# Expert, squared-ReLU and last-layer up-projections with the weights as TensorE's standing operand

## Chip, cores and metric

One Trainium2 chip, eight cores, the same program on each. A core works on its own 8 sequences of 10 tokens, so on T = 80 tokens; no core talks to another. The metric is the device time in microseconds of the slowest core. The time before is the median of three runs.

## What is computed

The model has four layers at width D = 512. Each has attention and a feed-forward part that adds to the residual. Layer 0 has one more attention before a mixture of experts. The three feed-forward parts that the change touches, cut to what matters:

```python
# layer 0: 8 experts, each 352 wide, top 2 of them weighted
eg = einsum('td,eid->eti', tok, wg);  eu = einsum('td,eid->eti', tok, wu)
eo = einsum('eti,edi->etd', silu(eg) * eu, wd)
moe_out = einsum('te,etd->td', combine, eo)
# layer 1: 2048 wide, weights quantised to int5 in blocks of 64, the best of 16 scales per block
h = maximum(x @ q(w_fc).T, 0);  out = (h * h) @ q(w_proj).T
# layer 2: 2048 wide, ternary weights (its structure is not touched)
# layer 3: 1408 wide, a scale for each hidden unit
g = (x @ gate_w.T) * gate_s;  u = (x @ up_w.T) * up_s
out = ((silu(g) * u) @ down_w.T) * down_s
```

## The kernel before, in words

Two programs are interleaved on every engine. One is the network itself, the list `steps`. The other, `quant`, quantises the weights of layers 1 and 2 while the network runs. A generator yields between the pieces of either, and the table `ORDER` says for PE, ACT and DVE how many pieces of the one run before the other takes its turn. The engines then work strictly in that written order.

**The quantiser.** Layer 1's weights are eight jobs of 128x2048 values. Each job tries 16 scales, which makes 128 candidates. A candidate is one `Place` on ACT (L1399, 2048 columns), eight fp8 matmuls on PE in two halves (L1427 and L1434; the first candidate of a job has four f32 ones, L1424, in place of L1427), two squares on ACT (L1452, 1024 columns each) and one sum on DVE (L1471). Between jobs DVE and ACT do a few more passes over 2048 columns, and PE turns the result (L1540). A half of PE's banks can only be written again after ACT has squared it. Twelve ternary jobs for layer 2 follow, mostly on DVE (L1644 to L1711).

**A feed-forward part** (`mlp`, classes `Up`, `HidTurn`, `Down`) runs over chunks of the hidden width: 352 for the experts (one chunk is one expert), 512 in layer 1, 352 in layer 3. For a chunk:

- `Up.pe` (L1059): the turned tokens xT (128x80 for each of KC = 4 depth chunks) are the standing operand, and the weights of the slab, 352 or 512 columns, move. The result lies as tokens x hidden, 80 partitions.
- `Up.late_act`: tanh of half the gate (L1075, L1069), or ReLU (L1073). `Up.late_dve`: the products that make silu(g) * u (L1099, L1109, the second with the expert's share as a number per partition), or the square (L1097). Layer 3 first multiplies by its two scales from 80 copies of each row (L1086, L1089).
- `HidTurn`: PE turns the hidden chunk in pieces of 128 (L1135), ACT copies it into hidT (L1144, L1145).
- `Down.pe` (L1185): hidT stands, the down weights move, 512 columns, summed over all chunks in one bank.

In f32, each matmul of the code is two MATMUL instructions with a weight load each in the trace. A transpose is one.

`Combine` works out the experts' shares on DVE; before the change only DVE reads them. Weights arrive through five slab buffers, loaded by SP in program order (L1970); a load waits until the slab five before has been read.

Of the kernel before, what the change touches and what calls it, by code (L numbers as in the profile page):

```python
# [25 lines left out]
P = 128  # L26
# [3 lines left out]
T = SPT * SEQ  # L30
# [19 lines left out]
    ],  # L50
    "act": [
# [5 lines left out]
    ],  # L57
    "dve": [
# [14 lines left out]
L3_I, L3_CHUNK = 1408, 352  # L73
# [68 lines left out]
def build(nc, ins, out):  # L142
    with ExitStack() as ctx:
# [10 lines left out]
        rows = [sb(f"rows{i}", [T, D]) for i in range(3)]  # L154
        row_out = [sb(f"row_out{i}", [T, D]) for i in range(2)]
        row_tmp = [sb(f"row_tmp{i}", [T, D]) for i in range(2)]
# [4 lines left out]
        masked = [sb(f"masked{i}", [T, 4, T]) for i in range(2)]  # L161
# [30 lines left out]
        l3_scales = [w_nat[0][0:T, 0:L3_I], w_nat[1][0:T, 0:L3_I]]  # L192
        hid_g = [w_nat[2][0:T, i * L3_CHUNK:(i + 1) * L3_CHUNK] for i in range(2)]
        hid_u = [w_nat[2][0:T, i * L3_CHUNK:(i + 1) * L3_CHUNK] for i in (2, 3)]
# [3 lines left out]
        for n, a in ATTN.items():  # L198
# [14 lines left out]
        up_banks, more_up_banks = Ring(banks[0:2]), Ring([banks[i] for i in (0, 1, 4, 5)])  # L213
        hid_rings = {"moe": Ring([banks[2]]), "relu2": Ring([banks[2], banks[4]]), "silu_rms": Ring([banks[2]]),
                     "scaled": Ring([banks[2], banks[6]])}
# [35 lines left out]
        routed = signal("routed")  # L251
        upped = signal("upped")
        gated = signal("gated")
        hid_scaled = signal("hid_scaled")
        hid_done = signal("hid_done")
        hid_turned = signal("hid_turned")
        hid_copied = signal("hid_copied")
# [1838 lines left out]
```

## Time and profile before

| | |
|---|---|
| median of 3 runs | 848.75 us (847.48 to 860.61) |
| profiled execution | 848.84 us |
| span of its slowest core, core 7 | 847.0 us |
| spans of the eight cores | 843.1 to 847.0 us |
| busy: PE, DVE, ACT | 664.9, 693.5, 619.0 us |
| experts | about 385 to 528 us |
| int5 quantiser's end | about 580 us |
| feed-forward of layer 1 | 603 to 650 us |
| feed-forward of layer 3 | 811 to 845 us |

A span runs from the first instruction to the last; the time of the execution has 1.8 us more around it. Busy time is the union of an engine's instructions as recorded, and records of instructions that follow each other closely overlap, so where a cost in a dense stream is wanted, the distance between starts is read.

### The profile page before, as it was taken

The page shows a single profiled execution, that of the slowest core. Times are in us where ns is not written, and L with a number is a line of the kernel's source. Part 1 is how long each engine was busy: PE and PEld are TensorE (multiplying, and loading weights), DVE is VectorE, ACT ScalarE, POOL GpSimd, SP SyncE. Part 2 cuts the span into 40 slices and gives each one's busy share as a digit, 9 for nine tenths or more (in the row PEclk, how much of TensorE's full clock was granted, in tenths as well). Part 3 has the DMA queues.
Part 4 walks back from the last instruction along what each step waited for, and adds up shares of the span by engine and source line. Part 5 has one row for each costly group of instructions (what it writes and reads, how often), then busy time and mean ns, then how long its engine had stood idle before and what let it go on. Part 6 is the DMA issues. An engine that isn't in the chain of part 4 may idle for free.

```text
span 847.0 us, 8479 instructions; the slowest of 8 cores (843.1 to 847.0 us)
## 1 busy us (share of the span) xinstructions
PE 664.9 (78%) x2947; PEld 310.0 (37%) x2947; DVE 693.5 (82%) x925; ACT 619.0 (73%) x614; POOL 18.8 (2%) x37
## 2 busy tenths in 40 slices
PE   2997657898867666998999998866897596967678
PEld 0333214433312223433444443334344462534333
DVE  4599999889999899999879778987899889963332
ACT  2899999999878989989989999966476335300100
POOL 5300000000000000000000000000000000000000
PEclk9999999999988998999999999985898657998599
DMA  6941000442501130153446454256789512655054
GB/s 213 318 150 62 0 1 1 130 162 84 179 42 58 34 100 0 38 171 99 140 160 184 143 163 164 75 198 199 199 253 278 194 53 74 150 174 152 6 173 151
DMA packets 41322, 108.53 MB, mean 128 GB/s; under 512 B 12048, under 2 KB 21056, under 8 KB 35520
## 3 DMA queue, kind: packets, MB, share of 16 engines
q1 hardware_dynamic: 16560, 77.58, 29.4%
q10 hardware_dynamic: 24720, 30.41, 11.6%
q8 instruction: 24, 0.39, 0.2%
q14 instruction: 18, 0.15, 0.1%
HBM read 96.28 MB, written 11.70 MB: 127 GB/s over the span
## 4 chain that ended last, share of the span: by engine, by line
DVE 42%; PE 32%; ACT 16%; issue 8%; DMA 1%; SPq 0%; ACTq 0%; DVEq 0%
DVE errs L1471 13%; ACT w_err L1452 9%; PE bank L1059 5%; PE half L1427 4%; PE half L1434 4%; PE bank L536 4%; ACT w_int L1399 4%; PE bank L1185 4%; PE bank L911 3%; PE half L1059 2%; DVE compact L740 2%; PE half L1424 1%; DVE w_nat L1519 1%; DVE w_int L1514 1%; PE bank L843 1%
## 5 line engine op out<-in xcount | busy, mean ns | idle before, releaser
L1471 DVE TENSOR_REDUCE errs<-w_err 128x32 f32<-128x2048 f32 x128 | 287.9, 2279 | 44.5 <-ACT w_err L1452 44.0
L1452 ACT ACTIVATE w_err<-half 128x1024 f32<-128x1024 f32 x256 | 254.7, 1071 | 22.4 <-PE half L1434 15.8
L1399 ACT ACTIVATE w_int<-w_ratio 128x2048 uint8<-128x2048 f32 x128 | 250.9, 1961 | 1.0 <-DVE w_ratio L1363 1.0
L1427 PE MATMUL half<-w_int,w_err 128*128 128x512 fp8e4 x480 | 149.2, 394 | 64.1 <-ACT w_err L1452 63.9
L1434 PE MATMUL half<-w_int,w_err 128*128 128x512 fp8e4 x512 | 157.0, 389 | 0.0
L1427 PEld LDWEIGHTS half<-w_int,w_err 128*128 128x128 bf16 x480 | 36.8, 99 | 159.7 <-ACT w_err L1452 132.2
L1434 PEld LDWEIGHTS half<-w_int,w_err 128*128 128x128 bf16 x512 | 51.3, 100 | 69.4 <-issue 15.4
L536 PE MATMUL bank<-slab,xT 128*80 128x512 f32 (+4 forms) x152 | 64.9, 567 | 4.6 <-DVE rows L599 3.0
L1059 PE MATMUL bank<-slab,xT 128*80 128x352 f32 (+1 forms) x184 | 65.7, 495 | 1.3 <-ACT xT L494 1.0
L911 PE MATMUL bank<-slab,oT 128*80 128x512 f32 x104 | 53.0, 643 | 1.5 <-ACT oT L850 1.5
L1185 PE MATMUL bank<-slab,hidT 128*80 128x512 f32 (+1 forms) x104 | 49.0, 593 | 0.0
L1059 PEld LDWEIGHTS bank<-slab,xT 128*80 128x80 f32 x184 | 28.0, 156 | 29.5 <-issue 9.6
L536 PEld LDWEIGHTS bank<-slab,xT 128*80 128x80 f32 x152 | 24.4, 171 | 30.6 <-issue 23.3
L1424 PE MATMUL half<-w_ratio,c_ident 128*128 128x512 f32 x64 | 31.8, 619 | 3.9 <-ACT w_nat L1545 3.5
L494 ACT COPY xT<-bank 128x320 f32<-128x320 f32 x9 | 3.9, 435 | 41.5 <-PE bank L485 41.5
L813 PE MATMUL bank<-c_ident,full 80*80 80x80 f32 x88 | 12.3, 293 | 22.5 <-DVE masked L736 13.7
L485 PE MATMUL bank<-c_ident,normed_row 80*128 80x80 f32 x36 | 5.7, 298 | 28.7 <-DVE normed_row L459 13.7
L911 PEld LDWEIGHTS bank<-slab,oT 128*80 128x80 f32 x104 | 16.4, 163 | 24.8 <-issue 19.9
L1540 PE MATMUL half<-c_ident,w_nat 128*128 128x128 f32 x128 | 17.4, 294 | 10.1 <-DVE w_nat L1519 5.8
L843 PE MATMUL bank<-fullT,vbuf 80*64 80x80 f32 (+2 forms) x224 | 23.2, 302 | 2.7 <-ACT oT L850 2.7
L843 PEld LDWEIGHTS bank<-fullT,vbuf 80*64 80x64 f32 (+2 forms) x224 | 20.4, 170 | 6.3 <-issue 5.5
L1592 ACT COPY w_err<-half 128x1024 bf16<-128x1024 bf16 x12 | 12.1, 1010 | 13.4 <-PE half L1586 13.4
(237 smaller groups left out, 880.7 us busy)
## 6 DMA issues: line engine op xcount, KB each, us to landing
w_nat<-in_n_L_gu ACTq DMA_DIRECT2D x8, 1024.0 KB, 7.7
slab<-in_moe_d SPq DMA_DIRECT2D x8, 768.0 KB, 4.4
slab<-in_moe_g SPq DMA_DIRECT2D x8, 704.0 KB, 4.1
slab<-in_moe_u SPq DMA_DIRECT2D x8, 704.0 KB, 4.2
slab<-in_L_wo SPq DMA_DIRECT2D x5, 1024.0 KB, 6.9
slab<-in_L0a_wq SPq DMA_DIRECT2D x4, 1024.0 KB, 14.9
slab<-in_L0a_wo SPq DMA_DIRECT2D x4, 1024.0 KB, 4.7
L_pr_store<-w_nat ACTq DMA_DIRECT2D x4, 1024.0 KB, 5.4
```

The lines of the kernel that those rows point to most:

```text
L536: i = e.matmul(self.bank[0:T, c:c + n], src[0:kn, k, :], w[0:kn, k, :], start=(k == 0), stop=(k == len(kw) - 1))
L843: i = e.matmul(mix_bank.ap[p:p + dp, c * T:(c + 1) * T], vbuf[:, v * dp:(v + 1) * dp], self.turn.g[:, j, :], start=True, stop=True)
L911: i = e.matmul(self.bank[0:T, :], oT[:, self.at + c, :], self.slab.by_depth(D)[:, c, :], start=(self.at + c == 0), stop=(self.last and c = ...
L1059: i = e.matmul(o, x[:, k, :], rhs, start=(k == 0 and x is xs[0]), stop=(k == KC - 1 and x is xs[-1]))
L1185: i = e.matmul(acc_bank.ap[0:T, :], x[0:n, j, :], w[0:n, j, :], start=(self.first and j == 0 and x is xs[0]), stop=(self.last and j == len ...
L1399: e.activation(c.r, c.job.v, ACT.Relu, bias=QMAX, scale=-1.0 / c.n).then_inc(q_placed.sem, 1)
L1424: e.matmul(bank, ident[:, :], c.job.v[:, part], start=True, stop=False)
L1427: e.matmul(bank, minus, c.before.r[:, part].bitcast(F8), start=False, stop=True, skip_group_check=True)
L1434: i = e.matmul(bank, plus, c.r[:, part].bitcast(F8), start=False, stop=True, skip_group_check=c.k > 0)
L1452: e.activation(c.d[:, half * HALF:(half + 1) * HALF], halves[half][:, :], ACT.Square, bias=-QMAX * c.n).then_inc(q_sq.sem, 1)
L1471: e.tensor_reduce(c.job.errs[:, c.k, :], by_group(c.d), AX, ALU.add).then_inc(q_read.sem, 1)
L1540: t = e.transpose(halves[self.half][:, i:i + P], self.job.w[:, c:c + P], ident[:, :])
```

## The change

In these three parts the roles of the operands are exchanged. A 128x128 block of the weights stands and xT moves, 80 columns, so the result lies as hidden x tokens with up to 128 partitions, block beside block in the bank. `HidTurn` falls away there, for DVE writes the product straight into hidT. Layer 2 keeps the old form under its own function.

With hidden units on partitions, an expert's share is a row and no longer a number per partition: a new step, `SpreadCombine`, spreads it over the partitions by matmul and ACT copies it, and DVE has one more product for each expert. Layer 3's scales become numbers per partition, two rows of eleven blocks turned once (`L3Scales`); tanh takes the gate's scale, and both scales go in one product. Layer 3's chunks become 384, 384, 384 and 256. The order of steps within `mlp` and the table `ORDER` are new as well. One of three `rows` buffers goes, and up-banks for experts and layer 1 are three.

```diff
-    "pe": [ 7, 9, 2, 4, 3, 4, 2, 4, 6, 4, 3, ...
+    "pe": [ 7, 9, 2, 4, 3, 4, 2, 4, 5, 4, 2, ...
...
-L3_I, L3_CHUNK = 1408, 352
+L3_I, L3_CHUNK, L3_WIDE = 1408, 128, 384
...
-        up_banks, more_up_banks = Ring(banks[0:2]), Ring([banks[i] for i in (0, 1, 4, 5)])
+        up_banks, more_up_banks = Ring(banks[0:3]), Ring([banks[i] for i in (0, 1, 4, 5)])
...
+        class UpStanding(Step):
...
+            def pe(self, e):
+                e.wait_ge(*self.ready)
+                for bank, free, (slab, w) in zip(self.banks, self.frees, self.mats):
...
+                    for b in range(self.blocks):
+                        if b:
+                            yield
+                        for k in range(KC):
+                            i = e.matmul(bank[:, b * T:(b + 1) * T], w(k, b), xT[:, k, :], start=(k == 0), stop=(k == KC - 1))
+                    i.then_inc(upped.sem, 1)
+            def late_act(self, e):
...
                 if self.kind == "relu2":
                     e.activation(self.e, g, ACT.Relu).then_inc(gated.sem, 1)
+                elif self.kind == "moe":
+                    e.activation(self.e, g, ACT.Tanh, scale=0.5).then_inc(gated.sem, 1)
...
+            def late_dve(self, e):
...
+                    e.tensor_tensor(o, x, x, ALU.mult).then_inc(hid_done.sem, 1)
                     return
+                e.scalar_tensor_tensor(out=x, in0=x, scalar=1.0, in1=g, op0=ALU.add, op1=ALU.mult).then_inc(in_order.sem, 1)
...
+                if self.kind == "moe":
+                    e.wait_ge(*spread_combine.copied)
+                    share = bc(masked[self.c // 4][:, self.c % 4, :], 1, self.blocks)
+                else:
+                    share = bc(both_s[:, self.block0:self.block0 + self.blocks], 2, T)
+                e.tensor_tensor(x, x, share, ALU.mult).then_inc(in_order.sem, 1)
...
+                e.tensor_tensor(o, x, u, ALU.mult).then_inc(hid_done.sem, 1)
+        class SpreadCombine(Step):
...
+            def pe(self, e):
+                e.wait_ge(*self.routed)
...
+                    for c in range(4):
+                        i = e.matmul(bank[:, c * T:(c + 1) * T], combine[:, 4 * half + c:4 * half + c + 1].broadcast_to([T, P]),
+                                     ident[0:T, 0:T], start=True, stop=True)
...
+            def late_act(self, e):
...
+                    e.copy(masked[half][:, :, :], bank[:, 0:4 * T].rearrange("p (c t) -> p c t", t=T)
+                           ).then_inc(spread_copied.sem, 1)
...
+        def mlp(kind, units, n, ups, down, ready, vectors=None):
+            up, nchunks = {}, -(-units // n)
+            for c in range(nchunks + 1):
+                if c < nchunks:
+                    up[c] = UpStanding(kind, c, n, min(n, units - c * n), ups(c), ready.ready)
+                    steps.append(up[c])
+                if c >= 1:
+                    dn = Down(kind, up[c - 1], down(c - 1), c == nchunks, vectors if c == nchunks else None)
+                if c < nchunks:
+                    steps.append(Late(up[c]))
+                if c >= 1:
+                    steps.append(dn)
...
-        emit(Combine(n.ready))
+        spread_combine = emit(SpreadCombine(emit(Combine(n.ready)).routed))
...
-        l3_loaded = Vectors(pairs=[(s, ins[n_]) for s, n_ in zip(l3_scales, ("l3_gate_s", "l3_up_s"))],
-                            after=[job.narrow for job in jobs[-2:]] + [jobs[INT5_JOBS - 1].slab.read])
...
+        l3_scales = emit(L3Scales(vec))
```

How the written order moves, at three places. First PE at the start of the experts, from the turn of the normed tokens on. L485 and L484 are the same turn, L983 and L982 the router's product, L1427/L1434 and L1533/L1540 the quantiser's fp8 products (eight make a candidate). Before:

```order
L485 MATMUL bank<-c_ident,normed_row 128x80 x4
L983 MATMUL bank<-gate_w,xT 80x8 x4
L1059 MATMUL bank<-slab,xT 80x352
L1427 MATMUL half<-w_int,w_err 128x512 x2
L1434 MATMUL half<-w_int,w_err 128x512 x2
L1427 MATMUL half<-w_int,w_err 128x512 x2
L1434 MATMUL half<-w_int,w_err 128x512 x2
L1059 MATMUL bank<-slab,xT 80x352 x3
```

Of the change, from the router's product on:

```order
L982 MATMUL bank<-gate_w,xT 80x8 x4
L1533 MATMUL half<-w_int,w_err 128x512 x2
L1540 MATMUL half<-w_int,w_err 128x512 x2
...
L1173 MATMUL bank<-c_ident,combine 128x80 x8
L1533 MATMUL half<-w_int,w_err 128x512 x2
L1540 MATMUL half<-w_int,w_err 128x512 x2
L1533 MATMUL half<-w_int,w_err 128x512 x2
L1540 MATMUL half<-w_int,w_err 128x512 x2
L1110 MATMUL bank<-xT,slab 128x80 x20
```

Between the router's product and the spreading (L1173) now stand two candidates, and one more before the first expert. Over the whole list, 86 candidates stood ahead of this stage's turn on PE and 34 between it and the turn of layer 1; now it is 91 and 30.

Second, ACT within the experts: one expert's tanh (L1075, then L1121) and the two copies of the turned hidden chunk, among the quantiser's work. Before:

```order
L1075 ACTIVATE row_tmp<-bank 80x352
L1399 ACTIVATE w_int<-w_ratio 128x2048
L1452 ACTIVATE w_err<-half 128x1024 x2
L1144 COPY hidT<-bank 96x80
L1145 COPY hidT<-bank 128x160
L1399 ACTIVATE w_int<-w_ratio 128x2048
```

Of the change, from the copies of the spread shares (L1180) on:

```order
L1180 COPY masked<-bank 128x320 x2
L1505 ACTIVATE w_int<-w_ratio 128x2048
L1558 ACTIVATE w_err<-half 128x1024 x2
L1121 ACTIVATE row_tmp<-bank 128x240
L1505 ACTIVATE w_int<-w_ratio 128x2048
L1558 ACTIVATE w_err<-half 128x1024 x2
```

The copies of the hidden chunk are gone, tanh has 240 columns for 352, and two copies of 320 columns are there once.

Third, the end of PE's program, the feed-forward of layer 3. Before, from its turn on:

```order
L1059 MATMUL bank<-slab,xT 80x352 x8
L1059 MATMUL half<-slab,xT 80x352 x8
L1135 MATMUL bank<-c_ident,row_out 128x80 x2
L1135 MATMUL bank<-c_ident,row_out 96x80
L1059 MATMUL bank<-slab,xT 80x352 x8
...
L1135 MATMUL half<-c_ident,row_out 96x80
L1185 MATMUL bank<-slab,hidT 80x512 x6
```

Of the change:

```order
L1197 MATMUL bank<-c_ident,vecs 128x11 x2
L1110 MATMUL bank<-xT,slab 128x80 x24
L1110 MATMUL half<-xT,slab 128x80 x24
L1274 MATMUL bank<-slab,hidT 80x512 x3
L1110 MATMUL bank<-xT,slab 128x80 x24
L1274 MATMUL bank<-slab,hidT 80x512 x3
L1110 MATMUL half<-xT,slab 128x80 x16
L1274 MATMUL bank<-slab,hidT 80x512 x5
```

Thirty-two wide products become 88 narrow ones, twelve transposes go, two small ones come, and twelve down products become eleven.

## Rows read from the trace of the kernel before

**Rows 1.** Stretches: us, busy PE, PEld, DVE, ACT, POOL, PEclk, DMA share, GB/s

```profile
200.00:300.00 100.00, 76.50 (x279) 30.43 (x278) 94.33 (x124) 89.10 (x81) 0.00 (x0) 0.93 0.28 92
300.00:385.00 85.00, 66.25 (x297) 30.48 (x295) 79.74 (x92) 80.96 (x77) 0.00 (x0) 0.96 0.25 73
385.00:528.00 143.00, 134.85 (x524) 58.71 (x525) 120.23 (x109) 136.73 (x134) 0.00 (x0) 0.99 0.48 152
603.00:650.00 47.00, 40.39 (x180) 16.89 (x180) 44.48 (x67) 32.27 (x29) 0.00 (x0) 0.97 0.86 250
```

**Rows 2.** The chain that ended last, layer 3's feed-forward (start, us, what)

```profile
811.27 6.39 PE bank L1059 x16
817.67 4.73 PE half L1059 x16
822.40 0.21 PE bank L1135 x3
827.56 2.58 PE bank L1185 x6
837.87 5.17 PE bank L1185 x12
```

**Rows 3.** ACT in order of time, inside the experts (start, us, what)

```profile
405.79 0.48 ACT L1075 ACTIVATE row_tmp<-bank 80x352 f32<-80x352 f32 x1
406.14 1.94 ACT L1399 ACTIVATE w_int<-w_ratio 128x2048 uint8<-128x2048 f32 x1
407.94 1.96 ACT L1452 ACTIVATE w_err<-half 128x1024 f32<-128x1024 f32 x2
409.75 0.27 ACT L1144 COPY hidT<-bank 96x80 f32<-96x80 f32 x1
...
410.04 1.98 ACT L1399 ACTIVATE w_int<-w_ratio 128x2048 uint8<-128x2048 f32 x1
```

**Rows 4.** Groups by shape, 385.6 to 528 us (busy us, mean ns, idle before)

```profile
L1434 PE MATMUL half<-w_int,w_err 128*128 128x512 fp8e4 x136 | 41.4, 386 | 0.0
L1427 PE MATMUL half<-w_int,w_err 128*128 128x512 fp8e4 x128 | 39.1, 388 | 5.6 <-ACT w_err L1452 5.6
L1185 PE MATMUL bank<-slab,hidT 128*80 128x512 f32 x32 | 15.9, 592 | 0.0
L1424 PE MATMUL half<-w_ratio,c_ident 128*128 128x512 f32 x16 | 7.9, 618 | 1.0 <-ACT w_nat L1545 1.0
L1109 DVE SCALAR_TENSOR_TENSOR row_out<-row_tmp,combine,bank 80x352 f32<-80x352 f32 x8 | 4.6, 574 | 1.0 <-PE bank L1059 0.8
L1099 DVE SCALAR_TENSOR_TENSOR row_tmp<-row_tmp,bank 80x352 f32<-80x352 f32 x8 | 4.1, 510 | 0.0
```

**Rows 5.** Groups by shape: a product of 320 columns, layer 1's square of 512

```profile
L736 DVE TENSOR_TENSOR masked<-bank,c_block 80x320 f32<-80x320 f32 x22 | 10.1, 481 | 2.5 <-PE half L724 1.6 <-PE bank L724 0.9
L1097 DVE TENSOR_TENSOR row_out<-row_tmp 80x512 f32<-80x512 f32 x4 | 2.8, 688 | 0.8 <-ACT row_tmp L1073 0.7
```

**Rows 6.** PE in order of time, a standing operand of 128 columns (start, us)

```profile
322.98 1.06 PE L843 MATMUL bank<-fullT,vbuf 80*128 80x80 f32 x8
323.88 0.60 PE L1427 MATMUL half<-w_int,w_err 128*128 128x512 fp8e4 x2
324.31 0.59 PE L1434 MATMUL half<-w_int,w_err 128*128 128x512 fp8e4 x2
```

**Rows 7.** In order of time: the router's product on PE, its shares on DVE

```profile
386.13 0.74 PE L983 MATMUL bank<-gate_w,xT 128*80 128x8 f32 x8 [0.51 <-ACT xT L494]
...
394.61 0.23 DVE L1013 TENSOR_SCALAR combine<-probs,small 80x8 f32<-80x8 f32 x1
```

**Rows 8.** PE alone by stretch (us, PE busy, PEclk, DMA share, GB/s)

```profile
790.00:795.00 5.00, 3.26 (x25) 0.50 0.00 2
812.00:814.00 2.00, 2.00 (x5) 0.50 0.00 0
814.00:817.00 3.00, 3.00 (x11) 0.97 0.04 6
```

More of the change, by code:

```diff
@@ L153, in build @@
         normed_row = sb("normed_row", [T, D])
-        rows = [sb(f"rows{i}", [T, D]) for i in range(3)]
+        rows = [sb(f"rows{i}", [T, D]) for i in range(2)]
         row_out = [sb(f"row_out{i}", [T, D]) for i in range(2)]
-        row_tmp = [sb(f"row_tmp{i}", [T, D]) for i in range(2)]
+        row_tmp = [sb(f"row_tmp{i}", [P, D]) for i in range(2)]
         kT, qT, oT = sb("kT", [P, KC, T]), [sb(f"qT{i}", [P, KC, T]) for i in range(4)], sb("oT", [P, 4 * KC, T])
@@ L160, in build @@
         ckvT, cqT = sb("ckvT", [P, 3, T]), sb("cqT", [P, 2, T])
-        masked = [sb(f"masked{i}", [T, 4, T]) for i in range(2)]
+        masked = [sb(f"masked{i}", [P, 4, T]) for i in range(2)]
         compact = [sb(f"compact{i}", [T, 8, SEQ]) for i in range(2)]
@@ L253, in build @@
         gated = signal("gated")
[L254 removed]
+        l3_turned = signal("l3_turned")
+        l3_scaled = signal("l3_scaled")
+        spread = signal("spread")
+        spread_copied = signal("spread_copied")
         hid_done = signal("hid_done")
@@ L334, in build, with __init__ @@
         class Vectors:
-            def __init__(self, *names, buf=None, pairs=None, after=()):
-                self.loaded, self.buf = signal("vectors_in" + (names or ("_l3",))[0]), buf
-                self.after, self.srcs, self.at, at = [buf.free] if buf and buf.free else [], [], [], 0
-                if pairs:
-                    self.after, self.srcs = after, pairs
+            def __init__(self, *names, buf, more=()):
+                self.loaded, self.buf = signal("vectors_in" + names[0]), buf
+                self.after, self.srcs, self.at, at = [buf.free] if buf.free else [], list(more), [], 0
                 for n in names:
@@ L1043, in pe @@
                 e.wait_ge(*self.ready)
-                for bank, free, done, (slab, w) in zip(self.banks, self.frees, self.upped, self.mats):
+                for bank, free, (slab, w) in zip(self.banks, self.frees, self.mats):
                     if slab is not self.mats[0][0]:
@@ L1061, in pe @@
+                        for x in x_parts:
+                            i = e.matmul(o, x[:, k, :], rhs, start=(k == 0 and x is x_parts[0]),
+                                         stop=(k == KC - 1 and x is x_parts[-1]))
                     i.then_inc(upped.sem, 1)
             def late_act(self, e):
-                g = self.banks[0][0:T, 0:self.n]
                 if self.e_free:
                     e.wait_ge(*self.e_free)
-                if self.kind == "scaled":
-                    e.wait_ge(*self.scaled[0])
-                    e.activation(self.e, self.g[:, :], ACT.Tanh, scale=0.5).then_inc(gated.sem, 1)
-                    return
+                e.wait_ge(*self.upped[0])
@@ new lines, in late_act @@
+                e.activation(self.e, self.banks[0][0:T, 0:self.n], ACT.Tanh, scale=0.5).then_inc(gated.sem, 1)
+            def late_dve(self, e):
+                g, u = (bank[0:T, 0:self.n] for bank in self.banks)
+                e.wait_ge(*self.gated)
+                if self.o_free:
+                    e.wait_ge(*self.o_free)
+                e.scalar_tensor_tensor(out=self.e, in0=self.e, scalar=1.0, in1=g, op0=ALU.add, op1=ALU.mult
+                                       ).then_inc(in_order.sem, 1)
+                e.wait_ge(*in_order.mark())
+                yield
+                e.wait_ge(*self.upped[1])
+                e.scalar_tensor_tensor(out=interleaved(self.o), in0=by_group_of(self.e), scalar=0.5, in1=by_group_of(u),
+                                       op0=ALU.mult, op1=ALU.mult).then_inc(hid_done.sem, 1)
+                e.wait_ge(*self.done)
+                e.bn_stats(stats[:, self.c, :], self.o).then_inc(in_order.sem, 1)
+                e.wait_ge(*in_order.mark())
@@ new lines, in build, with __init__, pe, late_dve @@
+        class L3Scales(Step):
+            def __init__(self, rows_in):
+                self.rows_in, self.bank_free = rows_in, turn_bank.free
+                self.turned, self.done = l3_turned.mark(), l3_scaled.mark()
+                turn_bank.free = self.done
+            def pe(self, e):
+                e.wait_ge(*self.rows_in.arrived)
+                if self.bank_free:
+                    e.wait_ge(*self.bank_free)
+                n = L3_I // P
+                for i, row in enumerate(scale_rows):
+                    t = e.transpose(turn_bank.ap[:, i * n:(i + 1) * n], row, ident[0:n, 0:n])
+                t.then_inc(l3_turned.sem, 1)
+            def late_dve(self, e):
+                n = L3_I // P
+                e.wait_ge(*self.turned)
+                e.tensor_scalar(half_gate_s[:, :], turn_bank.ap[:, 0:n], 0.5, None, ALU.mult).then_inc(in_order.sem, 1)
+                e.wait_ge(*in_order.mark())
+                e.tensor_tensor(both_s[:, :], half_gate_s[:, :], turn_bank.ap[:, n:2 * n], ALU.mult).then_inc(l3_scaled.sem, 1)
+                e.wait_ge(*self.done)
```

184 lines of the change are left out of this document (99 added, 85 removed), and 31 rows, old and new, of the table ORDER.

## The prediction

> **What bounds the kernel now.** I read the busy time of each engine by stretch first, then the experts' groups and order of time, then the chain that ended last. Up to 528 us ACT is the full engine: 136.73 of the experts' 143 us, and 80.96 of 85 before them [rows 1]. In layer 1's feed-forward DVE is, 44.48 of 47 us, with layer 2's ternary jobs. In layer 3's feed-forward nothing is left of the quantiser; PE runs without a gap from 811.27 to the last down product, and what follows is two DVE operations and the store [rows 2]. So one edit has three prices: an ACT price, a DVE price, a PE price.
>
> **Experts, ACT.** Starts give the cost in the full stream [rows 3]: tanh of 352 columns takes 406.14 - 405.79 = 0.35 us, the two copies 410.04 - 409.75 = 0.29, a square (409.75 - 407.94) / 2 = 0.905, and a Place 1.80, so a candidate costs 3.61. The new tanh has 240 columns, which no row shows. Between 352 columns (0.35) and 1024 (0.905) lie 0.83 ns a column; that gives 0.26 us for 240 and 0.32 for 320. Per expert 0.64 becomes 0.26: 8 x 0.38 = 3.0 us less. The spread shares add 2 x 0.32 = 0.6. ACT has 2.4 us less to do. Bounds: if 240 columns cost as 352, 1.7 us; if as the 160-column copy (0.19), 3.0.
>
> **Experts, DVE.** Two products of 352 columns, 510 and 574 ns [rows 4], become three of 240. Between 320 columns (481) and 512 (688) [rows 5] lie 1.08 ns a column, so 240 cost 0.39, three 1.18 against 1.08: 8 x 0.10 = 0.8 us more, beside ACT's work (DVE is busy 120.23 of 143). It costs nothing as long as ACT or PE sets the pace.
>
> **Experts, PE.** What does a 128-column f32 weight load with 80 columns moving cost? One form in the trace has it: eight products standing on 80x128 blocks of v, from 322.98 to 323.88, 0.1125 us each [rows 6]. It has 80 rows for the new 128, and I take its price. 80 columns moving cost only 0.07 where the load is lighter (three transposes in 0.21 [rows 2]), so the load sets this price and the product hides under it. The Trainium skill ("TensorE: Matmul & The Clock Gate", section LDWEIGHTS) puts a load at columns / 1.2 in ns, 107 for 128; the row agrees, and by the page's figure PE's work in the experts would be 384 x 0.005 = 2 us less, as an estimate. Before, an expert's up-projections were 16 instructions of 4.73 / 16 = 0.296 [rows 2], 4.73 us, and 0.21 of turning; now 2 matrices x 3 blocks x 4 depths x 2 = 48 x 0.1125 = 5.40. The third block has 96 real columns but loads 128. That is 8 x 0.46 = 3.7 us more, and 16 x 0.1125 = 1.8 for the spreading.
>
> Is there room? PE's records overlap, so I add its work up by distances between starts: 264 fp8 products x 0.215 [rows 4, 6] = 56.8, 16 f32 quantiser products x 0.43 (2.58 / 6 [rows 2]) = 6.9, 128 up x 0.296 = 37.9, 48 down (the 32 of [rows 4] and 16 of 96 rows) x 0.43 = 20.6, and 56 transposes 5.2: 127.4 of 143 us. The order now has 30 candidates in the stretch, not 34. PE: 127.4 - 4 x 1.72 + 3.7 + 1.8 = 126.0. ACT: 136.7 - 4 x 3.61 - 2.4 = 119.9. PE is now the fuller engine. Filled as ACT is now (95.6%), the stretch takes 132 us, against 143 - 14.4 - 2.4 = 126 if ACT still set it. So up to 6 us comes back as ACT waiting for PE. Against this, the five candidates that moved ahead of the experts fall where ACT was idle 10.9 + 4.0 us [rows 1] and PE loaded to three quarters; they may fill some 5. I set these two against each other, and keep the 2.4 us of ACT. Bounds for the experts: -8 (nothing comes back, idle time is filled) to +13 (PE is filled only to 127.4 / 143 = 89%, as before, so the stretch takes 141, and nothing is filled ahead of it).
>
> **The new wait.** `SpreadCombine` stands ahead of the first expert on PE and waits for DVE's router, which had no reader on PE. The quantiser queues behind it on PE. Before, the shares were ready 394.84 - 386.87 = 8.0 us after the router's product [rows 7], with sums of the quantiser between them on DVE; two candidates, 7.2 us of ACT, are now written between. I cost it at nothing; bare, it is 1 to 3 us once, inside the bounds above.
>
> **Layer 1.** DVE is full, so its square counts: 512 to 320 columns, 4 x 0.207 = -0.8 us. ACT loses a copy and columns, PE 16 transposes, and gains 128 x 0.1125 = 14.4 for 32 x 0.43 = 13.8; all beside DVE.
>
> **Layer 3.** PE's work is the path. The clock stands at half, 1.2 GHz, until 814.2 and at 2.4 GHz behind it [rows 8]: the first sixteen old products took 6.24 us by their starts (6.39 with their drain [rows 2]). The work before, by starts, is 6.24 + 3 x 4.73 + 12 x 0.07 + 24 x 0.43 = 31.6 us. The new: two small turns, 0.2. In the 2.7 us left at half clock no row shows the new product; by the clock's ratio it costs 0.225 (bounds 0.13, if only the moving columns slow down, and 0.225), so 12 of them. The other 176 - 12 take 164 x 0.1125 = 18.45, and 22 down instructions 9.5. Sum 30.8: -0.8 us (bounds -1.8 and -0.8 by the price at half clock). DVE's scale products, tanh and the turns lay under PE and cost no more than their PE time; the last chunk's product has 6 down instructions (2.6 us) over it. The slabs hold the same bytes; the third gate slab is asked for when the first is read, by this working some 10 us before use.
>
> Sum against the profiled execution's 848.84: -2.4 - 0.8 - 0.8 = -4.0, 844.8 us. That execution lies on the median, 848.75. A difference of 2% is about what a measurement of this kernel can tell from no change; this is 0.5%.
>
> **The rivals.**
> A. *PE's clock stays at half under the new products* (slower). The array streams 67 of every 112 ns in them. For it: in layer 3's attention, small products with pauses run at 0.50 [rows 8]. Against it: after 811.3 PE was busy without a gap and the clock came back, and the v products ran at full clock among others. It would be settled in layer 3: 164 x 0.1125 = +18.5 us, and in layer 1 another 3 to 5 beyond DVE's cover: 864 to 869. From 4.0 / 0.1125 = 36 products at half clock beyond the first 12 it decides the sign.
> B. *The load is not hidden behind the product before it.* Each then costs 0.1125 + 0.067 = 0.18. PE in the experts gets 384 x 0.067 = 26 us, layer 3 12, layer 1 some 5: 893. Against it stand the eight products, whose distance is the load alone [rows 6]. The Trainium skill, same page, Part 3, says a load overlaps a running product only where they use different row groups, which is this rival; the row speaks against it.
> C. *The experts' stretch turns PE-bound* and nothing is filled before. With PE filled to 95.6% 6 us come back, with 89% 15: 851 to 860.
> D. *The new order packs better.* ACT's 15 us of idle time between 200 and 385 us and DVE's 23 in the experts shrink by more than I allow: 832 to 841; beyond 2%, under 832, only if nearly all of it goes.
>
> **How the numbers follow.** Forecast (841 to 850) 50%, C 21%, D 16% with 4% of it under 832, A 10% of which half lies over 866, B 3%. So faster 0.04, within 2% 0.87, slower 0.09. The range 834 to 861 leaves out part of D, all of A and B: about 0.19. The likeliest's own is 841 to 850.
>
> **What would show it.** The new up-product's starts 0.11 us apart in all three places (0.18: B; 0.22 lasting past some 3 us: A). ACT busy in the experts per candidate falls, tanh about 0.26. In the experts, waits of ACT's squares for PE above today's 2 us say C. Layer 3 from the first up-product to the last down: 31 us. The forecast is wrong if the ends of the experts, counted in candidates done, move by more than 5 us either way.

## The result, and the profile after

The changed kernel takes 879.88 us (median of 4), the kernel before beside it on the same chip 853.24: a ratio of 1.030 (95% interval 1.023 to 1.037), slower by over 2%. Some executions of every kernel here run some per cent longer at a lower granted clock on one die, and every ratio leaves these out, while a median holds them. The profiled execution took 877.52 us with a span of 875.7 us; before it was 848.84 and 847.0.

Where the time went, by the turns of the norms on PE (medians over the eight cores, in us; in brackets the candidates that ACT has in the stretch, counted by their squares):

| stretch | before | after | difference |
|---|---|---|---|
| start to the experts' turn | 385.0 (85) | 408.0 (91) | +23.0 |
| experts' turn to layer 1's | 142.0 (34) | 135.6 (30) | -6.4 |
| layer 1's turn to its MLP's | 73.5 (9) | 70.0 (7) | -3.5 |
| layer 1's MLP | 49.6 | 52.1 | +2.5 |
| layer 2's attention | 60.1 | 63.5 | +3.4 |
| layer 2's MLP, layer 3's attention | 98.0 | 98.2 | +0.2 |
| layer 3's MLP to the end | 36.7 | 45.6 | +8.9 |

The stretches of the kernel after, to be read against [rows 1] (busy PE, PEld, DVE, ACT, POOL, clock, DMA share, GB/s): from the experts' turn to layer 1's, then layer 1's MLP.

```profile
408.00:543.60 135.60, 128.34 (x740) 81.60 (x740) 108.30 (x106) 119.97 (x108) 0.00 (x0) 1.00 0.49 160
...
613.60:665.70 52.10, 46.42 (x248) 32.70 (x248) 39.65 (x59) 28.06 (x23) 0.00 (x0) 0.80 0.73 208
```

ACT's work in the experts is the forecast one (119.9), and PE has 128.34 of 135.6 us, where 126.0 was forecast. In layer 1 PE is now fuller than DVE, and its clock is down to 0.80 on the mean. What ACT waited for shows in its waits (sum, times, longest), first after from 422 to 529 us, then before from 399 to 506, the same 107 us behind the first products of the experts:

```profile
ACT w_err L1558 <- PE half L1540: 6.8, 9, 1.9
ACT w_nat L1651 <- PE half L1646: 3.7, 2, 2.4
ACT row_tmp L1121 <- PE bank L1110: 3.6, 5, 1.4
```

```profile
ACT w_err L1452 <- PE half L1434: 2.0, 2, 1.0
ACT w_nat L1545 <- PE half L1540: 0.7, 2, 0.3
ACT row_tmp L1075 <- PE bank L1059: 0.6, 1, 0.6
```

14.1 us against 3.3. The chain that ended last, layer 3's MLP, answers to [rows 2]:

```profile
831.53 10.46 PE bank L1110 x48
841.99 10.24 PE half L1110 x48
852.23 3.77 PE bank L1274 x6
856.00 5.32 PE bank L1110 x48
```

And PE alone by stretch (busy, clock, DMA share, GB/s), as in [rows 8]. The first row is the first part of layer 1's MLP, the others are layer 3:

```profile
613.60:636.00 22.40, 20.24 (x93) 0.54 0.57 168
...
826.00:831.00 5.00, 0.50 (x4) 0.96 0.50 157
831.00:852.00 21.00, 20.82 (x98) 0.50 0.35 114
852.00:856.00 4.00, 4.00 (x10) 0.69 0.47 133
856.00:862.00 6.00, 6.00 (x50) 1.00 0.69 206
```

The same 48 products take 10.46 us at half clock and 5.32 at full: 0.22 and 0.11 us apart. Before 825.8 PE worked at full clock, then it stood still for 4.3 us, until 830.1, while DVE made the norm, and soon after it came back the clock was at half. 96 narrow products without a gap did not bring the clock back; it rose only once the wide down products (512 columns moving) ran, and the next 48 narrow ones kept it.

The experts' groups by shape answer to [rows 4]:

```profile
L1110 PE MATMUL bank<-xT,slab 128*128 128x80 f32 x384 | 44.9, 273 | 0.0
...
L1147 DVE TENSOR_TENSOR row_tmp<-row_tmp,masked 128x240 f32<-128x240 f32 x8 | 3.3, 407 | 0.3
L1153 DVE TENSOR_TENSOR hidT<-row_tmp,bank 128x240 f32<-128x240 f32 x8 | 3.2, 403 | 9.8 <-PE bank L1110 9.8
L1140 DVE SCALAR_TENSOR_TENSOR row_tmp<-row_tmp,bank 128x240 f32<-128x240 f32 x8 | 3.2, 395 | 0.0
L1121 ACT ACTIVATE row_tmp<-bank 128x240 f32<-128x240 f32 x8 | 3.0, 381 | 3.6 <-PE bank L1110 3.6
```

Last, the start of the experts, as in [rows 7]: the router's product, the shares, and the load of the spreading that waited for them.

```profile
410.86 0.68 PE L982 MATMUL bank<-gate_w,xT 128*80 128x8 f32 x8
...
418.30 0.23 DVE L1012 TENSOR_SCALAR combine<-probs,small 80x8 f32<-80x8 f32 x1
418.58 1.86 PEld L1173 LDWEIGHTS bank<-c_ident,combine 80*128 80x128 f32 x16 [0.53 <-DVE combine L1012]
```

The wait itself is 0.53 us. But the first product of an expert starts at 422.16, 13.4 us after the norm's turn on this core (408.80); before it started at 386.72, 1.6 us after its turn (385.12). PE does less meanwhile: the stretch of 14 us from the turn on, all engines, after and then before.

```profile
408.00:422.00 14.00, 10.05 (x60) 5.58 (x61) 13.48 (x22) 14.00 (x16) 0.00 (x0) 1.00 0.00 1
```

```profile
385.00:399.00 14.00, 12.94 (x52) 5.92 (x52) 13.31 (x26) 12.29 (x13) 0.00 (x0) 0.88 0.18 52
```

### The profile page after: what moved, and what is told of

The parts are those of the page before. It is cut to its first block, busy times and chain, and to the rows that moved or that the text cites. A ratio compares the mean times of both kernels' runs of the same rounds, so it can differ in the third digit from the quotient of the medians.

```text
span 875.7 us, 9294 instructions; the slowest of 8 cores (871.1 to 875.7 us)
## 1 busy us (share of the span) xinstructions
PE 683.2 (78%) x3375; PEld 368.7 (42%) x3375; DVE 691.0 (79%) x931; ACT 615.6 (70%) x595; POOL 18.8 (2%) x37
## 4 chain that ended last, share of the span: by engine, by line
PE 44%; DVE 37%; ACT 10%; issue 7%; SPq 1%; DMA 1%; ACTq 0%; DVEq 0%
DVE errs L1577 11%; PE bank L1110 9%; PE half L1533 6%; PE half L1540 6%; ACT w_err L1558 5%; PE bank L1274 5%; PE bank L910 4%; PE bank L535 3%; DVE compact L739 2%; ACT w_int L1505 2%; PE half L1110 2%; PE bank L842 2%; DVE masked L735 1%; PE bank L686 1%; PE half L1530 1%
## 5 line engine op out<-in xcount | busy, mean ns | idle before, releaser
L1533 PE MATMUL half<-w_int,w_err 128*128 128x512 fp8e4 x480 | 150.2, 396 | 67.0 <-ACT w_err L1558 66.9
L1540 PE MATMUL half<-w_int,w_err 128*128 128x512 fp8e4 x512 | 157.9, 391 | 0.0
L1533 PEld LDWEIGHTS half<-w_int,w_err 128*128 128x128 bf16 x480 | 37.1, 100 | 162.4 <-ACT w_err L1558 130.2
L1110 PEld LDWEIGHTS bank<-xT,slab 128*128 128x128 f32 x576 | 79.0, 219 | 5.5 <-issue 2.1
L1540 PEld LDWEIGHTS half<-w_int,w_err 128*128 128x128 bf16 x512 | 51.5, 101 | 70.0 <-issue 16.6
L1110 PE MATMUL bank<-xT,slab 128*128 128x80 f32 x576 | 79.0, 302 | 0.3 <-ACT xT L493 0.3
L535 PE MATMUL bank<-slab,xT 128*80 128x512 f32 (+4 forms) x152 | 63.1, 546 | 9.2 <-DVE rows L598 7.4
L535 PEld LDWEIGHTS bank<-slab,xT 128*80 128x80 f32 x152 | 23.4, 164 | 32.2 <-issue 23.8
L484 PE MATMUL bank<-c_ident,normed_row 80*128 80x80 f32 x36 | 5.8, 298 | 36.6 <-DVE normed_row L458 20.7
L812 PE MATMUL bank<-c_ident,full 80*80 80x80 f32 x88 | 10.9, 267 | 17.4 <-DVE masked L735 10.3
L1274 PEld LDWEIGHTS bank<-slab,hidT 128*80 128x80 f32 (+1 forms) x102 | 15.0, 157 | 19.1 <-issue 17.2
```

The lines of the kernel that those rows point to most:

```text
L535: i = e.matmul(self.bank[0:T, c:c + n], src[0:kn, k, :], w[0:kn, k, :], start=(k == 0), stop=(k == len(kw) - 1))
L1110: i = e.matmul(bank[:, b * T:(b + 1) * T], w(k, b), xT[:, k, :], start=(k == 0), stop=(k == KC - 1))
L1274: i = e.matmul(acc_bank.ap[0:T, :], x[0:n, j, :], w[0:n, j, :], start=(self.first and j == 0 and x is xs[0]), stop=(self.last and j == len ...
L1533: e.matmul(bank, minus, c.before.r[:, part].bitcast(F8), start=False, stop=True, skip_group_check=True)
L1540: i = e.matmul(bank, plus, c.r[:, part].bitcast(F8), start=False, stop=True, skip_group_check=c.k > 0)
```

## The experiments

Where only a part is in the new form, the rest is before's code and order, unless it is said otherwise.

**Layer 3 alone.** Only layer 3's MLP is in the new form (`standing_mlp` is the new `mlp`, beside the old one).

```
-        last_sum = mlp("scaled", L3_I // L3_CHUNK, L3_CHUNK,
...
+        last_sum = standing_mlp("scaled", L3_I, L3_WIDE, lambda c: [l3_slab(w, c) for w in ("L3_g", "L3_u")],
```

> The kernel before with layer 3's feed-forward alone in the new form. Clock theory (a stream of narrow products alone does not bring PE's clock back from half, only wide ones do): the first 96 up-products start 0.21 us apart, up to the first down products, so layer 3 takes about 40 us for 31.6, and the kernel is 8 to 9 us slower, about 1.01. The price by the recorded sum (clock back after some 3 us): 0.8 us faster, 0.999. If the loss of the change sits only in the order and the experts: also no change here.

857.89 us, ratio 1.011 (1.009 to 1.013). Up to layer 3's turn each stage lies where before's does (808.0); from there 45.6 us against 36.7. Its rows (PE by stretch):

```profile
812.00:832.00 20.00, 20.00 (x93) 0.50 0.36 119
832.00:834.00 2.00, 2.00 (x5) 0.63 0.84 233
834.00:840.00 6.00, 6.00 (x50) 1.00 0.56 149
```

So the whole +8.9 belongs to this edit. By the forecast's own sum, 84 more products at half clock (96 for 12) cost 84 x 0.1125 = 9.5 us, less the 0.8 forecast as gain: 8.7, so the clock explains it. The spare products below test that.

**Layer 1 alone.** Only the squared ReLU MLP is in the new form.

```
-        written = mlp("relu2", 4, MLP_CHUNK, lambda c: [quantised_slab("L1_fc", c)],
+        written = standing_mlp("relu2", 4 * MLP_CHUNK, MLP_CHUNK, lambda c: [quantised_slab("L1_fc", c)],
```

> The kernel before with layer 1's feed-forward alone in the new form; in that stretch it takes the changed kernel's order. Clock theory: the first 64 up-products run at half clock, 0.21 us apart, about 6 us more PE time of which DVE's ternary work covers a part; the kernel is 3 to 5 us slower, 1.004 to 1.006. Rival (DVE is full there, so its narrower square counts and PE does not): 0.8 us faster, 0.999.

849.35 us, ratio 1.0005 (0.9996 to 1.0015): nothing, with the MLP's stretch 49.2 us. The half clock that the first theory expected for 64 products lasted for about ten. Yet PE's order is the changed kernel's up to the last jobs of the stretch: four wide products of a ternary job, then 48 narrow ones. Here, and then in the changed kernel:

```profile
606.23 1.89 PE L1803 MATMUL half<-w_err,ident 128*128 128x512 bf16 x4 [2.62 <-DVE w_err L1779]
607.91 6.50 PE L1156 MATMUL bank<-xT,slab 128*128 128x80 f32 x48
```

```profile
616.02 1.89 PE L1774 MATMUL half<-w_err,ident 128*128 128x512 bf16 x4
618.22 10.53 PE L1110 MATMUL bank<-xT,slab 128*128 128x80 f32 x48 [0.32 <-ACT xT L493]
```

PE alone by stretch around the first narrow products, again here and then in the changed kernel:

```profile
603.30:607.90 4.60, 1.98 (x7) 0.50 0.70 194
607.90:610.00 2.10, 2.10 (x12) 0.50 0.37 59
610.10:614.20 4.10, 4.10 (x39) 1.00 0.63 224
```

```profile
609.00:615.00 6.00, 2.55 (x20) 1.00 0.50 162
616.00:618.20 2.20, 1.89 (x4) 0.50 0.66 150
618.20:628.50 10.30, 10.28 (x48) 0.50 0.58 166
```

With this form alone the clock fell 3.0 us ahead of the wide products and came back 2.1 us into the narrow ones (on the other seven cores some 3.5 and 1.6). In the changed kernel it fell 0.5 us ahead of the wide ones (up to 2.4 on the other cores) and stayed down. So neither the form nor this order alone decides it, but when the fall comes. The changed kernel's own code shows the same: in the executions of warm3 and narrow3 below, which leave this MLP as it is, one core of eight each (core 5, core 3) got the clock back some 2 us into the 48 products and took 44.6 us for the stretch, the other seven 51.2 to 52.8.

**Experts alone, and the order alone.** The first has the experts in the new form and the new order up to their end. The second has before's form throughout and the new order only up to the experts' turn; behind it stands before's order, less the candidates that moved ahead.

> The kernel before with the experts alone in the new form, with the changed kernel's order up to the end of the experts. PE-bound theory: the experts' stretch costs some 7 us more than ACT's share of it, and what stands ahead of it another 5, so 11 to 14 us slower, 1.013 to 1.016. Rival (ACT still sets the pace and all the loss is the clock in layers 1 and 3): 2 us faster, 0.998.

> The kernel before, all in the old form, but up to the turn of the normed tokens ahead of the experts its three engines run in the changed kernel's order (five more candidates stand there, and five fewer in the experts). If the order ahead of the experts costs what the two traces say: 4 to 6 us slower, 1.005 to 1.007. If the new form of the experts itself costs it all and the moved candidates only fill idle time: within 1 us of before, or up to 3 us faster.

864.79 us, 1.019 (1.017 to 1.021), and 861.35 us, 1.014 (1.012 to 1.016). With no new product at all, this order costs 1.4%: 407 us to the experts (+21.9 for 6 more candidates, their full 3.61 each), and 130.3 us for 28 in place of 142.0 for 34. At ACT's price the second should have given back what the first took; it gave 11.7. Most of the difference lies in a hole of this run's own: where the moved candidates are missing, 38 instructions of the old products follow each other with no candidate between, and ACT works 5.95 of the first 13.6 us:

```profile
411.40:425.00 13.60, 11.94 (x51) 6.26 (x52) 8.77 (x21) 5.95 (x8) 0.00 (x0) 1.00 0.42 120
```

So the run shows the price of the candidates ahead of the experts, and not that any such order must lose 1.4%. experts_alone is 3.4 us slower still, but as it hasn't this hole, the difference doesn't price the form.

**Less work for PE, in both kernels.** The last of the four depths of the experts' gate and up products is left out, so the result is no longer the model's; the rest runs as it was. The edit of the changed kernel:

```
+                        depth = KC - 1 if self.kind == "moe" else KC
-                        for k in range(KC):
+                        for k in range(depth):
```

> The changed kernel without the last of the four depth products in the experts' up-projections (the result is then not the model's): 96 instructions, 10.8 us of PE work less in the experts, nothing else. PE-bound theory: the experts' stretch of 135.6 us falls by 5 to 10 us. ACT sets the pace: by 1 us or less.

> The kernel before without the last depth product in the experts' up-projections: 32 instructions, 9.5 us of PE work less in the experts. If ACT set the pace there, as the prediction read it: the stretch of 142.0 us falls by 1 us or less. If PE set it too: by 4 to 9 us.

In the changed kernel the experts' stretch falls from 135.6 to 125.3 us (868.05 us, 1.023), nearly all of the 10.8 us taken from PE (96 products of 0.1125). In the kernel before the like cut gives 142.0 to 140.7 and no change of the whole (848.40, 1.0005). So ACT sets the pace there before, and PE after.

**Spare products ahead of layer 3.** In the changed kernel 20 products with 512 columns moving run while PE waits for the norm; nothing reads their results.

```
                 n = self.n
+                if getattr(n, "warm", None):
+                    bank, free, count = n.warm
...
+                    for _ in range(count):
+                        e.matmul(bank.rearrange("p (a b) -> p a b", a=4), ident16[:, :], bc(ident16[:, :], 1, 4), start=True, stop=True)
                 e.wait_ge(*n.normed)
```

> The changed kernel with 20 spare wide products (a standing identity, 512 bf16 columns moving, into a bank that nobody reads) on PE ahead of the last norm's turn, where PE waits for DVE. They only change what PE did before the narrow products. If a narrow stream cannot raise the clock but can hold it: the first 96 up-products of layer 3 start 0.11 us apart from the first on, and the kernel is 9 to 10 us faster than the changed one (about 1.02 of before). If a narrow stream cannot hold it either: the clock falls again inside those 96 and the gain is 3 us or less. If the clock is not the cause of the long up-products: no change.

866.79 us, 1.022 (1.020 to 1.024), with layer 3's stretch 34.5 us instead of 45.6, on all eight cores. The 96 products keep the full clock:

```profile
826.00:831.00 5.00, 4.39 (x24) 1.00 0.51 168
831.00:842.00 11.00, 11.00 (x99) 1.00 0.51 158
```

> As the kernel with spare products ahead of layer 3, and the same 20 ahead of layer 1's feed-forward too. Clock theory: the stretch of layer 1's feed-forward falls from 52 us to 47 to 50, and the kernel gains another 2 to 5 us. If the order alone sets that stretch (ternary work of DVE moved behind it): less than 1 us.

The same ahead of layer 1's MLP too: 859.09 us, 1.014 (1.012 to 1.015). Layer 1's stretch falls from 52.1 to 43.3 us and layer 2's attention from 63.5 to 62.5, and the kernel gains 7.7 us on warm3, where 2 to 5 were expected.

**Spare products of the narrow kind.** Instead of the 20 wide ones, 36 f32 products of 128 columns loaded and 80 moving (72 instructions).

```
+                    for _ in range(count):
+                        e.matmul(bank[:, 0:T], ident[:, :], ident[:, 0:T], start=True, stop=True)
```

> The changed kernel with 36 spare products of the narrow kind (load of 128 columns, 80 columns moving, f32, about 4 us at full clock and 8 at half) ahead of layer 3's MLP, in the place where 20 wide ones held the clock and took 11 us off. Theory 1, that the narrow kind does not hold or bring back the clock: the clock falls to half at or shortly after them, the 96 products of layer 3 are 0.21 us apart and the kernel stays at 876 to 884 us. Theory 2, that any activity in the wait does it (the clock fell because TensorE stood idle before the products): 0.1125 us apart as with the wide ones, and the kernel at 866 to 869.

Theory 2 held for the clock, but the kernel came out at 872.47 us, 1.026 (1.024 to 1.028), above its 866 to 869. The spare products took 8.0 us, longer than the wait, so the turn came 3.6 us later. The clock held:

```profile
826.00:831.00 5.00, 5.00 (x48) 1.00 0.52 165
831.00:842.00 11.00, 10.39 (x95) 1.00 0.23 74
```

So narrow products hold a full clock as wide ones do. It was PE's standing still in the wait that lost it. Getting it back is another matter: wherever it rose among narrow products in the runs here, wide ones ran with them or shortly before, as in layer 1.

**The experts in the new form with before's balance.** As many candidates ahead (85) and among them (34) as before; the order of candidates among the products was carried over by hand.

> The kernel before with the experts in the new form (weights standing, nothing turned back, the shares spread) but with the balance of before: as many candidates ahead of the experts (85) and among them (34) as before. Theory 1, that the new form is even with the old one on TensorE and that the loss of the change came with its order: the experts' stretch stays at 142 to 144.5 us, where in the changed kernel it was 135.6 us for six candidates fewer, which cost 21 us ahead of it; TensorE busy for about 134 to 136 us of it, ScalarE for about 130, and the whole kernel at 848 to 851 us, within 0.4% of before. Theory 2, that the new form itself loses time however it is ordered: the stretch above 147 us and the kernel above 853. Theory 3, that it frees ScalarE (six turn copies and an activation shorter) and gains when candidates stay where they were: the stretch at 137 to 139 us and the kernel at 843 to 846.

> As experts_form (experts in the new form, 85 candidates ahead and 34 among them as before), with one thing mended: there the order that was carried over left the first 48 products of the first expert in one row, without a candidate between, at half clock from 398.8 to 409.3, and ScalarE stood still for 12 us; from candidate 94 to candidate 126 it lost nothing against before. Here candidates stand between the first products again. Theory 1, that the new form is even once the balance is kept: the experts' stretch 142 to 145 us, candidate 100 no more than 3 us behind before's, the kernel at 848.5 to 853. Theory 2, that 34 candidates and the new form do not fit on TensorE together: candidates fall behind steadily over the stretch, 147 us or more, and the kernel above 855.

864.65 us (1.017) and 868.62 us (1.024): theory 1 missed in both, and the figures are those that theory 2 gave. But it says that the form loses all along the stretch, and most of the loss stands at its start. Where the candidates start on ACT (first square of each, counted from 0, in us, on the slowest core of each kernel):

| candidate | before | after | experts_form | experts_form2 | experts_form3 | experts_form4 |
|---|---|---|---|---|---|---|
| 86 | 390.1 | 391.4 | 389.6 | 391.3 | 391.6 | 391.6 |
| 88 | 398.6 | 398.6 | 411.1 | 402.0 | 400.0 | 401.2 |
| 94 | 423.3 | 423.4 | 439.3 | 428.2 | 434.6 | 428.7 |
| 100 | 450.7 | 454.7 | 465.9 | 468.4 | 461.3 | 455.3 |
| 106 | 475.5 | 480.7 | 490.0 | 496.0 | 485.4 | 479.4 |
| 126 | 556.7 | 567.5 | 570.2 | 576.3 | 565.6 | 559.7 |

In experts_form the spreading stood ahead of the first expert. The clock fell at 391.6, after PE had waited 2.1 us for ACT's squares and before it waited for the router, and 48 products ran in a row at half clock with no candidate between:

```profile
398.00:412.00 14.00, 13.39 (x56) 11.38 (x56) 4.08 (x2) 3.15 (x3) 0.00 (x0) 0.50 0.23 71
```

ACT worked 3.15 of those 14 us. Mending it by hand, experts_form2 made other clumps (48 and 40 products in a row at 418 and 430) and lost another 6 us by candidate 106. But where candidates and products alternate as before, nothing is lost: from the 106th to the 126th before takes 81.2 us, experts_form 80.2, experts_form2 80.3. The kernel after takes 86.8. The table also tells where the changed kernel loses: up to the 94th candidate, at 423, it is level with before although six more stand ahead of the experts' turn; by the 100th it is 4.0 us behind, by the 126th 10.8. The loss builds up while the experts' products run.

**The spreading behind the first expert.** The same balance, and the spreading's place changed (on two other banks): PE does the first expert's products first.

```
-        spread_combine = emit(SpreadCombine(emit(Combine(n.ready)).routed))
+        spread_combine, moe_routed = None, emit(Combine(n.ready)).routed
...
                     steps.append(up[c])
+                    if kind == "moe" and c == 0:
+                        spread_combine = SpreadCombine(moe_routed)
+                        steps.append(spread_combine)
```

> Experts in the new form, before's balance of candidates (85 ahead, 34 among them) and before's pattern of candidates among the products, as in experts_form; the one thing changed against it is the place of the spreading of the shares: it stands behind the first expert's products on TensorE instead of ahead of them (on two other banks), so that no product of an expert waits for the router. In the changed kernel and in both forms run so far the first expert product starts 13 to 18 us after the norm's turn, where before it started 1.7 us after it. Theory 1, that this place is what the experts lost by: the first product within 3 us of the turn, candidate 96 within 3 us of before's 433.5, the experts' stretch 141 to 144 us, the kernel at 847 to 851. Theory 2, that TensorE can't take 34 candidates and the new form however it starts: 147 us or more in the stretch and 853 or more for the kernel.

856.88 us, 1.010 (1.008 to 1.011). The first product starts 1.6 us after the turn (386.71 to 388.31), and 8 of 16 us are back, short of the expected 847 to 851. As an estimate, up to 5 of the 8 are the clock, for the first expert's 48 products no longer run at half (48 x 0.10 us). What is left is a wait for banks, in PE's waits from 397 to 418 us:

```profile
PE bank L1155 <- DVE hidT L1198: 2.5, 1, 2.5
PE bank L1155 <- ACT masked L1224: 1.5, 1, 1.5
```

> As experts_form3, with two places in the hand-set order changed at the start of the experts: ScalarE copies the spread shares about one candidate earlier and VectorE finishes the first expert right behind it, about two candidates earlier. In experts_form3 TensorE stood 1.5 us on that copy and 2.5 us on the first expert's hidden rows, for the banks of the second expert's products, fell to half clock and left ScalarE without a candidate for 4.7 us; candidates fell 11 us behind before's between the 89th and the 96th and 2 us of it came back by the 126th. Theory 1, that this bank wait and the clock that falls in it are what is left: candidate 96 no more than 5 us behind before's 433.5, the kernel at 848 to 852. Theory 2, that the new form lacks TensorE time: candidate 96 as before within 2 us of 444.7, the kernel at 855 or more.

852.37 us, 1.005 (1.002 to 1.008). Both waits are gone and the stretch takes 144.3 us, 2.3 more than before:

```profile
399.00:418.00 19.00, 17.12 (x106) 11.28 (x104) 17.90 (x15) 18.80 (x16) 0.00 (x0) 1.00 0.36 117
```

**Everything in the new form.** Experts as in experts_form4, before's balance, and spare wide products ahead of layer 1's and layer 3's MLP.

> All three parts in the new form, experts as in experts_form4, and the spare wide products ahead of layer 1's and layer 3's MLP. Theory 1: 845 to 850 us, even with before. Theory 2: 853 or more, as all_form3_warm's 854.4.

Ratio 1.0014 (1.000 to 1.003), from executions of 849.2 to 850.1 us; the median of all ten is 863.54. The same kernel with the experts of experts_form2 took 868.15 us (1.026), with those of experts_form3 854.43 (1.007); 846 to 851 and 845 to 849 had been expected.

**What beats both.** Layer 1 and layer 3 in the new form with spare products, and as a control the kernel before with nothing but the spare products.

> The kernel before with the squared ReLU MLP and layer 3's MLP in the new form, the experts as before, and 20 spare products of 512 columns ahead of each of the two inside the wait for the norm (their results go nowhere). Theory 1, that narrow products keep a full clock but do not bring it back: layer 3's stretch 29 to 30 us against 31.6 before, the clock at 1.0 in it, layer 1's about 1 us shorter than before, the kernel at 845 to 847, that is 0.2 to 0.4% faster than before. Theory 2, that the narrow products pay their own price elsewhere (a load that is not hidden, DVE behind): 848 to 850.

> The kernel before, unchanged but for the same 20 spare products ahead of each of the two MLPs. It tells what of a gain is the warming and what the form. Theory 1: before has about 3 to 4 us of its layer 3 products at half clock, which the spare products would take away: layer 3's stretch 30 us against 31.6, layer 1's the same, the kernel at 846 to 847.5. Theory 2, the wide products are at the mercy of DVE and ScalarE there and the clock costs nothing: 848 to 849, same as before.

847.86 us, 0.9965 (0.9953 to 0.9978), and 848.61 us, 0.9978 (0.9969 to 0.9987). Layer 3's stretch is 34.6 and 35.4 us against 36.7. The first is the fastest version found, 0.35% under before; 0.22% comes with the spare products alone, and for the form some 0.1% is left, which these intervals can't tell from nothing. Ahead of layer 1 the spare products aren't free: in before_warm the stretch ahead of its MLP is 2.3 us longer, while the MLP is 3.0 shorter. Against before_warm, which has the same spare products, all_form4_warm (1.0014) is 0.36% slower, and the intervals don't meet.

## Why the prediction was wrong

It said 844.8 us, range 834 to 861; it was slower by over 2%. Four of its steps failed.

1. *Layer 3: "in the 2.7 us left at half clock ... so 12 of them".* It was 96. This is rival A's mechanism, priced at 18.5 us for all 164 and given 10%. Measured, +8.9 us, since the down products between the chunks brought the clock back. The step took the return at 814.2 [rows 8] as a matter of time, although it had come under wide products. warm3 and narrow3 add that what drops the clock is PE's idle time in the norm, and with the clock held the stretch falls from 45.6 to 34.5 us. The Trainium skill ("TensorE: Matmul & The Clock Gate", Part 1) says that the clock is throttled by default and that matmul activity releases it. For the holding the traces agree. For the release they don't, with 20.7 us of narrow products without a gap at 0.50, and the measurement decides.

2. *Experts: "I set these two against each other".* Neither part was of the size taken. The moved candidates filled nothing: they cost 23.0 us ahead of the experts, where six at 3.61 are 21.7 (on PE five moved, on ACT six). The give-back was larger than 6: at ACT's price 4 candidates and 2.4 us should have made the stretch 125.2 us, and it was 135.6, so 10.4 came back (10.3 of it again in after_less_pe). The working had the facts: PE 126.0 was the fuller engine, and it measured 128.3. But it filled PE and ACT over the whole stretch, where the stretch has two parts: 13.2 us with PE busy for 10.05, and 122.4 with PE busy for 118.3. This is rival C with its second half (nothing filled before), given 21%. By the prediction's own sign, the time at which candidates are done, the loss is 10.8 us at the 126th. order_ahead shows the cost ahead of the experts with the old products too; how much comes back behind depends on how the rest is ordered.

3. *The new wait: "I cost it at nothing".* As a wait it is 0.53 us. Its cost is what it holds back: no expert product starts for 13.4 us, while PE has little else (10.05 of 14 us busy), and then all of PE's expert work must fit between fewer candidates. Moving it behind the first expert (experts_form3) took 8 us off experts_form, up to 5 of them by the clock, and serving the banks in time (experts_form4) 4.5 more. The changed kernel has the full clock there, so it can't lose those 5. What the place costs in the changed kernel's own order stays open.

4. *Layer 1: "DVE is full, so its square counts".* In the kernel before this form alone changes nothing. In the changed kernel PE ran its first 22 us at 0.54 of the clock and became the full engine (46.42 against DVE's 39.65 of 52.1), and some ternary work that had lain there was done later, in layer 2's attention. -0.8 was forecast, +2.5 and +3.4 measured, and warm13 takes 7.7 us back. The failed term is again PE's at full clock, here by the moment of the fall: with nearly the same order of products the clock came back in time in layer1_alone.

Smaller slips, without weight in the result: B's 893 us adds its 43 us to the time before, where on the forecast it would be 888. And the transposes of [rows 2] don't have a lighter load; the trace gives it 128 columns of f32 too. That the load sets the price shows in the router's eight products, which load 80 columns and move only 8, 0.072 us apart by their starts. Why a transpose's load goes at 0.07 no run here tells.

What held: the product's price of 0.1125 us, read from eight products of another line, at full clock in all three places; the load isn't serial (B is out); DVE's three products of 240 columns 1.21 us, by their records, for 1.18; tanh by starts 0.25 (407.90 to 408.15 in experts_form3) for 0.26; ACT as the bound of the experts before. With the order and the clock seen to, the form comes within 0.14% of the kernel before, but not of that kernel with the same spare products; whether those 0.36% lie in the form or in the order isn't shown.

## What to carry to other kernels

When products become narrow, first ask at which clock they start: here a wait of PE just before them left them at half, in layer 3 they didn't bring it back themselves, and 20 spare products in the wait held it there at no cost. When a new operation stands ahead of an engine's work, count not its wait but how much work it holds back and whether that still fits behind it. One order of instructions can run at either clock, on one core and on another, as layer 1 showed. A candidate moved out of a stretch saves its price there only while the engine that prices it stays the full one.

## What the runs showed of the hardware

- After 4.3 us in which PE stood still, the clock fell to half, and 96 products (128 columns loaded, 80 moving, f32) ran 20.7 us without a gap at 0.50; it rose while the down products with 512 moving ran. The same narrow products kept a clock that was up, 96 in a row (warm3, narrow3).
- With four wide bf16 products ahead of the narrow ones the clock came back 2.1 us into these in layer1_alone, and did not in the changed kernel, where the fall came 0.5 us ahead of the wide ones in place of 3.0.
- The narrow products' distance doubles as the clock halves, from 0.1117 to 0.215 us, load and all.
- Load and product overlap though each product uses all 128 rows: 384 took 44.9 us, 0.117 each. 80 columns loaded and 8 moving are 0.072 us apart; with 80 moving (0.067 by 0.43 for 512) one after the other would make some 0.13, as an estimate.
